# A two-pass feed-forward and windowed-attention kernel: unit 2, the first output rows and attention row 3 one slot earlier, values in three buffers

## The diff under test

`LATE` puts down 34 behind `scores(1, 1)` in attention slot 1, where it stood in slot 2. Unit 2 takes its statistics, power and normalization one slot earlier, and unit 7 takes its columns, logits, routing and combine one slot later. The first output rows (`Y_ROWS` of unit 0), the statistics and the normalization of attention row 0 move one slot earlier; on PE `combine_to_columns` now stands behind the downs, columns and logits of a first-pass slot, and the waits on p1 follow the new order. The output rows of unit 3 and the whole chain of attention row 3 (statistics to values) move one slot earlier, the values of row 3 by two, and those of row 2 by one; `v_one` has three buffers, so `v_rows(a)` waits for the weighted values of row a - 2. On ACT `copy_y(3)` stands behind the exponentials of its slot, and `columns_hi(0)` ahead of `weights_hi(1)`; on DVE `add_ffn` stands ahead of `sum_logits` and `attention_layernorm`.

```diff
--- before.py
+++ after.py
@@ -65,15 +65,15 @@
 LATE_SLOTS = [(FFN1, s) for s in range(PASS, SLOTS)]
-LATE = {(ATTN, 0): (31, 32), (ATTN, 1): (33,), (ATTN, 2): (34, 35)}
-
-
-X_STATS = {(FFN1, 13): 2, (FFN1, 17): 3, (ATTN, 10): 4, (ATTN, 16): 5, (FFN2, 8): 6, (FFN2, 16): 7}
-X_POW = {(FFN1, 14): 2, (FFN1, 18): 3, (ATTN, 11): 4, (ATTN, 17): 5, (FFN2, 9): 6, (FFN2, 17): 7}
-X_NORM = {(FFN1, 15): 2, (FFN1, 19): 3, (ATTN, 11): 4, (FFN2, 1): 5, (FFN2, 10): 6, (FFN2, 18): 7}
-X_COLUMNS = {(FFN1, 1): 1, (FFN1, 15): 2, (FFN1, 20): 3, (ATTN, 12): 4, (FFN2, 2): 5, (FFN2, 11): 6, (FFN2, 19): 7}
-X_LO = {(FFN1, 2): 1, (FFN1, 16): 2, (FFN1, 21): 3, (ATTN, 13): 4, (FFN2, 3): 5, (FFN2, 12): 6, (FFN2, 20): 7}
-LOGITS = {(FFN1, 3): 1, (FFN1, 16): 2, (FFN1, 21): 3, (ATTN, 13): 4, (FFN2, 3): 5, (FFN2, 12): 6, (FFN2, 20): 7}
+LATE = {(ATTN, 0): (31, 32), (ATTN, 1): (33, 34), (ATTN, 2): (35,)}
+
+
+X_STATS = {(FFN1, 12): 2, (FFN1, 17): 3, (ATTN, 10): 4, (ATTN, 16): 5, (FFN2, 8): 6, (FFN2, 16): 7}
+X_POW = {(FFN1, 13): 2, (FFN1, 18): 3, (ATTN, 11): 4, (ATTN, 17): 5, (FFN2, 9): 6, (FFN2, 17): 7}
+X_NORM = {(FFN1, 14): 2, (FFN1, 19): 3, (ATTN, 11): 4, (FFN2, 1): 5, (FFN2, 10): 6, (FFN2, 18): 7}
+X_COLUMNS = {(FFN1, 1): 1, (FFN1, 15): 2, (FFN1, 20): 3, (ATTN, 12): 4, (FFN2, 2): 5, (FFN2, 11): 6, (FFN2, 20): 7}
+X_LO = {(FFN1, 2): 1, (FFN1, 16): 2, (FFN1, 21): 3, (ATTN, 13): 4, (FFN2, 3): 5, (FFN2, 12): 6, (FFN2, 21): 7}
+LOGITS = {(FFN1, 3): 1, (FFN1, 16): 2, (FFN1, 21): 3, (ATTN, 13): 4, (FFN2, 3): 5, (FFN2, 12): 6, (FFN2, 21): 7}
 ROUTE_STEPS = 18
 ROUTE = {(FFN1, 0): (0, 0, 3), (FFN1, 1): (0, 3, 5), (FFN1, 2): (0, 5, 7), (FFN1, 3): (0, 7, 9), (FFN1, 4): (0, 9, 11),
          (FFN1, 5): (0, 11, 13), (FFN1, 6): (0, 13, 18),
@@ -82,22 +82,22 @@
          (FFN1, 17): (2, 0, 4), (FFN1, 18): (2, 4, 8), (FFN1, 19): (2, 8, 13), (FFN1, 20): (2, 13, 18),
          (FFN1, 22): (3, 0, 4), (FFN1, 23): (3, 4, 8), (FFN1, 24): (3, 8, 13), (FFN1, 25): (3, 13, 18),
          (ATTN, 14): (4, 0, 5), (ATTN, 15): (4, 5, 10), (ATTN, 16): (4, 10, 14), (ATTN, 17): (4, 14, 18)}
-for _kind, _first, _runs in ((FFN2, 4, (5,)), (FFN2, 13, (6,)), (FFN2, 21, (7,))):
+for _kind, _first, _runs in ((FFN2, 4, (5,)), (FFN2, 13, (6,)), (FFN2, 22, (7,))):
     for _j, _r in enumerate(_runs):
         for _i, (_a, _b) in enumerate(((0, 4), (4, 7), (7, 10), (10, 13), (13, 18))):
             ROUTE[(_kind, _first + CH * _j + _i)] = (_r, _a, _b)
 COMB = {(FFN1, 7): 0, (FFN1, 14): 1, (FFN1, 21): 2, (FFN1, 26): 3, (FFN2, 0): 4, (FFN2, 10): 5, (FFN2, 19): 6,
-        (FFN2, 27): 7}
-Y_COPY = {(FFN1, 20): 0, (FFN1, 24): 1, (FFN1, 33): 2, (ATTN, 3): 3, (FFN2, 15): 4, (FFN2, 24): 5, (FFN2, 33): 6}
-Y_ROWS = {(FFN1, 22): 0, (FFN1, 25): 1, (FFN1, 34): 2, (ATTN, 4): 3, (FFN2, 16): 4, (FFN2, 25): 5, (FFN2, 34): 6}
-
-XA_STATS = {(FFN1, 23): 0, (FFN1, 27): 1, (ATTN, 0): 2, (ATTN, 4): 3}
-XA_NORM = {(FFN1, 24): 0, (FFN1, 28): 1, (ATTN, 1): 2, (ATTN, 5): 3}
-XA_COLUMNS = {(FFN1, 26): 0, (FFN1, 30): 1, (ATTN, 3): 2, (ATTN, 7): 3}
-Q_PROJ = {(FFN1, 27): 0, (FFN1, 31): 1, (ATTN, 4): 2, (ATTN, 8): 3}
-KV_PROJ = {(FFN1, 28): 0, (FFN1, 32): 1, (ATTN, 4): 2, (ATTN, 8): 3}
-K_LO = {(FFN1, 28): 0, (FFN1, 32): 1, (ATTN, 5): 2, (ATTN, 9): 3}
-V_ROWS = {(FFN1, 29): 0, (FFN1, 34): 1, (ATTN, 6): 2, (ATTN, 10): 3}
+        (FFN2, 28): 7}
+Y_COPY = {(FFN1, 20): 0, (FFN1, 24): 1, (FFN1, 33): 2, (ATTN, 2): 3, (FFN2, 15): 4, (FFN2, 24): 5, (FFN2, 33): 6}
+Y_ROWS = {(FFN1, 21): 0, (FFN1, 25): 1, (FFN1, 34): 2, (ATTN, 3): 3, (FFN2, 16): 4, (FFN2, 25): 5, (FFN2, 34): 6}
+
+XA_STATS = {(FFN1, 22): 0, (FFN1, 27): 1, (ATTN, 0): 2, (ATTN, 3): 3}
+XA_NORM = {(FFN1, 23): 0, (FFN1, 28): 1, (ATTN, 1): 2, (ATTN, 4): 3}
+XA_COLUMNS = {(FFN1, 26): 0, (FFN1, 30): 1, (ATTN, 3): 2, (ATTN, 6): 3}
+Q_PROJ = {(FFN1, 27): 0, (FFN1, 31): 1, (ATTN, 4): 2, (ATTN, 7): 3}
+KV_PROJ = {(FFN1, 28): 0, (FFN1, 32): 1, (ATTN, 4): 2, (ATTN, 7): 3}
+K_LO = {(FFN1, 28): 0, (FFN1, 32): 1, (ATTN, 5): 2, (ATTN, 8): 3}
+V_ROWS = {(FFN1, 29): 0, (FFN1, 34): 1, (ATTN, 5): 2, (ATTN, 8): 3}
 Q_SPREAD = {(FFN1, 33): (0, 0), (FFN1, 35): (0, 1), (ATTN, 2): (1, 0), (ATTN, 4): (1, 1), (ATTN, 7): (2, 0),
             (ATTN, 8): (2, 1), (ATTN, 11): (3, 0), (ATTN, 12): (3, 1)}
 BIAS = {(FFN1, 32): 0, (FFN1, 30): 1, (ATTN, 3): 2, (ATTN, 9): 3}
@@ -187,7 +187,7 @@
         q_hi, q_lo = sb("q_hi", [P, SEQ], F32R), sb("q_lo", [P, SEQ], F32R)
         k_hi, k_lo = sb("k_hi", [HD, SEQ], F32R), sb("k_lo", [HD, SEQ], F32R)
         v_cols = sb("v_cols", [64, KROW])
-        v_one = sb("v_one", [P, 2, B64, 32])
+        v_one = sb("v_one", [P, 3, B64, 32])
         q_stage = sb("q_stage", [4 * PARTS, 4, SEQ], F32R)
         q_rep = sb("q_rep", [P, 2, B32 // 2, 4, 32], F32R)
         k_diag = sb("k_diag", [P, 2, B32 // 2, 4, W32], F32R)
@@ -616,8 +616,8 @@
             weights_hi(0)
             act.wait_ge(x_in[0], 16)
             normalize(0)
+            columns_hi(0)
             weights_hi(1)
-            columns_hi(0)
             weights_hi(2)
             normalize(1)
             logits_lo(0)
@@ -631,7 +631,7 @@
                     silu(n)
                 if slot in X_NORM and kind != ATTN:
                     normalize(X_NORM[slot])
-                if slot in Y_COPY:
+                if slot in Y_COPY and kind != ATTN:
                     copy_y(Y_COPY[slot])
                 if slot in XA_COLUMNS:
                     attention_columns(XA_COLUMNS[slot])
@@ -650,6 +650,8 @@
                 if kind == ATTN and 0 <= t - 2 < NG:
                     exps(t - 2, 2)
                     exps(t - 2, 3)
+                if slot in Y_COPY and kind == ATTN:
+                    copy_y(Y_COPY[slot])
                 if kind == ATTN and 0 <= t - 3 < NG:
                     copy_o(t - 3)
                 if kind == ATTN and 0 <= t - 4 < NG:
@@ -809,8 +811,8 @@
             def v_rows(a):
                 dve.wait_ge(v_psum, a + 1)
-                wait(dve, pv_psum, G4 * (a - 1))
-                dve.tensor_copy(v_one[:, a % 2, :, 0:HD], p0[:, 0:B64 * 32].rearrange("p (i d) -> p i d", d=32)
+                wait(dve, pv_psum, G4 * (a - 2))
+                dve.tensor_copy(v_one[:, a % 3, :, 0:HD], p0[:, 0:B64 * 32].rearrange("p (i d) -> p i d", d=32)
                                 [:, :, 0:HD]).then_inc(v_done, 1)
             def negated_max(n, h):
@@ -889,14 +891,14 @@
                     negated_max(t, 0)
                 if slot in X_STATS and kind != ATTN:
                     layernorm(X_STATS[slot])
+                if slot in Y_ROWS:
+                    add_ffn(Y_ROWS[slot])
                 if slot in LOGITS and kind != ATTN:
                     sum_logits(LOGITS[slot])
                 if slot == (FFN1, 18):
                     attention_weights_lo()
                 if slot in XA_STATS and kind != ATTN:
                     attention_layernorm(XA_STATS[slot])
-                if slot in Y_ROWS:
-                    add_ffn(Y_ROWS[slot])
                 if slot in XA_COLUMNS:
                     attention_columns_lo(XA_COLUMNS[slot])
                 if slot in Q_PROJ:
@@ -967,8 +969,8 @@
             def combine_to_columns(r):
                 pe.wait_ge(route_step, ROUTE_STEPS * (r + 1))
-                if r in (1, 2):
-                    pe.wait_ge(comb_t_done, r)
+                if r == 1:
+                    pe.wait_ge(comb_t_done, 1)
                 elif r == 4:
                     pe.wait_ge(logits_done, 5)
                 elif r == 5:
@@ -1023,9 +1025,7 @@
             def y_to_rows(u):
                 pe.wait_ge(y_copied, u + 1)
-                if u == 0:
-                    pe.wait_ge(comb_t_done, 3)
-                elif u in (1, 3):
+                if u == 3:
                     pe.wait_ge(x_added, u)
                 else:
                     pe.wait_ge(comb_t_done, u + 2)
@@ -1104,7 +1104,7 @@
                     if g == 0:
                         pe.wait_ge(v_done, a + 1)
                 for j in range(4):
-                    ins = pe.matmul(pY[32 * j:32 * j + 32, 0, 256 * b:256 * (b + 1)], v_one[:, a % 2, 2 * g + b],
+                    ins = pe.matmul(pY[32 * j:32 * j + 32, 0, 256 * b:256 * (b + 1)], v_one[:, a % 3, 2 * g + b],
                                     probs[:, n % 2, 2 * b + j // 2, 256 * (j % 2):256 * (j % 2 + 1)],
                                     start=True, stop=True)
                 if b == 1:
@@ -1154,7 +1154,7 @@
                     logits(LOGITS[slot])
                 if slot in Y_ROWS:
                     y_to_rows(Y_ROWS[slot])
-                if slot in COMB and kind != ATTN:
+                if slot in COMB and kind == FFN2:
                     combine_to_columns(COMB[slot])
                 if slot in XA_COLUMNS:
                     attention_to_columns(XA_COLUMNS[slot])
@@ -1166,6 +1166,8 @@
                     columns(X_COLUMNS[slot])
                 if slot in LOGITS and kind == FFN1:
                     logits(LOGITS[slot])
+                if slot in COMB and kind == FFN1:
```

(1 more changed line is left out.)

## The computation

```python
x = L0_attn_x                                  # (4, 512, 128) f32
x = x + 0.5 * ffn(layernorm(x))
x = x + attention(layernorm(x))
x = x + 0.5 * ffn(layernorm(x))

def ffn(x):                                    # 16 routed experts and a shared one
    combine = gate(x)                          # grouped top 4 of 16, scaled, dense (n, 16)
    inter = silu(x @ w_gate[e]) * (x @ w_up[e])
    return sum_e combine[:, e] * (inter @ w_down[e]) + shared(x)

def attention(x):                              # 16 heads of 8, one k and v, window +-32
    q, k, v = x @ Wq.T, x @ Wk.T, x @ Wv.T
    p = softmax(where(abs(i - j) <= 32, q @ k.T / sqrt(8), -1e30))
    return (p @ v) @ Wf.T + bf
```

## Baseline

| | us |
|---|---|
| median of 3 runs | 297.64 |
| lowest, highest | 293.15, 300.12 |
| profiled execution | 298.31 |
| its span, first to last instruction | 296.5 |
| mean granted clock of TensorE, share of full speed | 0.983 |

### Its profile

How to read it: one execution, slowest core, us unless ns; L and a number is a source line. 1 busy time by engine, 2 the same in 40 slices (tenths; PEclk the granted TensorE clock), 3 DMA queues, 4 the chain that set the end, 5 groups by cost and what they waited for, 6 DMA issues and landing times.

```text
span 296.5 us, 4515 instructions
## 1 busy us (share of the span) xinstructions
PE 271.3 (92%) x1316; PEld 177.3 (60%) x1316; DVE 188.7 (64%) x564; ACT 150.8 (51%) x281; POOL 120.2 (41%) x108
## 2 busy tenths in 40 slices
PE   8998979988999996989898689998999998999995
PEld 3676756555667653566566356556666565666662
DVE  4778955976864456577577357854695895793231
ACT  4775456335334512776586547786635625633220
POOL 5500384841999176413401200005323823651940
PEclk9999999999999998999999879999999999999999
DMA  6800896593538596265956811107101800803611
GB/s 193 258 4 7 259 170 193 173 123 104 185 99 304 127 217 155 64 167 141 157 153 152 134 34 53 36 7 216 67 3 32 256 22 21 269 15 115 208 39 35
DMA packets 44689, 36.82 MB, mean 124 GB/s; under 512 B 19744, under 2 KB 33144, under 8 KB 44664
## 3 DMA queue, kind: packets, MB, share of 16 engines
q1 hardware_dynamic: 43384, 36.39, 46.6%
q10 hardware_dynamic: 1280, 0.13, 0.4%
HBM read 31.71 MB, written 4.84 MB: 123 GB/s over the span
## 4 chain that ended last, share of the span: by engine, by line
PE 52%; DVE 12%; DMA 12%; issue 10%; ACT 8%; POOL 3%; SPq 2%; ACTq 0%; DVEq 0%; POOLq 0%
PE pY L1021 15%; PE pU L1094 4%; PE pU L941 3%; PE pG L941 3%; DVE neg_max L822 3%; PE pU L943 3%; PE pU L942 3%; PE pG L943 3%; PE pG L942 3%; PE pY L1107 3%; DMA q_t<-q_dram 3%; PE pG L1079 3%; POOL ring L473 2%; DMA c_all<-comb_dram 2%; DMA q_t<-max_t 2%
## 5 line engine op out<-in xcount | busy, mean ns | idle before, releaser
L473 POOL TENSOR_TENSOR ring<-ring,c_all 128x512 f32<-128x512 f32 x57 | 71.9, 1284 | 69.3 <-DMA c_all<-comb_dram 59.4
L785 DVE TENSOR_TENSOR ring<-ring,pU 128x512 f32<-128x512 f32 x64 | 43.7, 682 | 39.4 <-PE pU L943 28.2
L548 ACT ACTIVATE ring<-pG 128x512 f32<-128x512 f32 x64 | 37.9, 597 | 60.0 <-PE pG L943 59.7
L1021 PE MATMUL pY<-ring,wd_sb 128*128 128x512 f32 x128 | 64.7, 601 | 0.0
L941 PE MATMUL pG<-xt_hi,wg_hi 128*128 128x512 f32 x72 | 46.4, 644 | 1.9 <-ACT ring L548 1.8
L584 ACT ACTIVATE probs<-pU 128x512 f32<-128x512 f32 x64 | 34.8, 598 | 18.3 <-PE pU L1094 17.3
L822 DVE TENSOR_REDUCE neg_max<-pG 128x8 fp32r<-128x768 f32 x32 | 30.6, 956 | 13.2 <-PE pG L1079 13.1
L458 POOL TENSOR_TENSOR rstd<-var_eps,half 128x4 f32<-128x4 f32 x8 | 8.1, 1010 | 62.1 <-DVE var_eps L689 62.1
L941 PE MATMUL pU<-xt_hi,wu_hi 128*128 128x512 f32 x72 | 29.0, 403 | 0.9 <-DVE probs L785 0.5
L943 PE MATMUL pG<-xt_lo,wg_hi 128*128 128x512 f32 x72 | 28.4, 395 | 0.0
L1021 PEld LDWEIGHTS pY<-ring,wd_sb 128*128 128x128 f32 x128 | 23.4, 191 | 8.2 <-issue 5.0
(11 more groups left out here) (135 smaller groups left out, 442.3 us busy)
## 6 DMA issues: line engine op xcount, KB each, us to landing
c_all<-comb_dram SPq DMA_DIRECT2D x64, 256.0 KB, 4.5
q_stage<-q_dram SPq DMA_DIRECT2D x16, 192.0 KB
q_t<-q_dram SPq DMA_DIRECT2D x16, 192.0 KB
k_diag<-k_dram SPq DMA_DIRECT2D x32, 72.0 KB
q_dram<-q_hi SPq DMA_DIRECT2D x8, 256.0 KB, 3.9
X<-x SPq DMA_DIRECT2D x4, 256.0 KB, 4.5
q_t<-qrows_dram SPq DMA_DIRECT2D x2, 512.0 KB
q_dram<-q_lo SPq DMA_DIRECT2D x4, 256.0 KB, 4.3
```

What stands on the lines that cost most here:

```text
L473: pool.tensor_tensor(ring_at(n), ring_at(n), c_all[:, n % CH], ALU.mult)\
L548: act.activation(ring_at(n), pG[:, n % 2], ACT.Silu).then_inc(silu_done, 1)
L785: dve.tensor_tensor(ring_at(n), ring_at(n), pU[:, n % 2], ALU.mult).then_inc(gu_done, 1)
L1021: pe.matmul(pY[:, u % 2], wd_sb[:, D * e:D * (e + 1)], ring_at(n), start=e == 0, stop=e == CH - 1)\
```

## A guess before measuring

PE's fixed work plus its idle stretches, with half-speed time, was taken to bound the kernel. The terms 0.2 + 0.2 + 1.2 + 0.9 - 0.7 + 0 + 1.3 = 3.1 us, against 297.64, gave 294.5 us, range 289.0 to 300.0.

## Timing with the edit

Run time went down by 1.2%.

The changed kernel takes 292.85 us (median of 20 runs, 288.94 to 294.68), the kernel before 297.41 us (median of 20, 293.15 to 304.62): a ratio of 0.988 with a 95% interval of 0.985 to 0.992, so 3.5 us less (2.5 to 4.6). The forecast was 294.5 us.

What follows compares the result with a forecast made beforehand.

Steps and rivals of the forecast that it cites:

- Start: At the start, columns_hi(0) first on ACT passes two weight casts: gain 0.2 us (0 to 0.6).
- Unit 2: Wait for normalized rows: statistics move ahead of one gu, but hids queue behind rstd on POOL; gain 0.2 us.
- rstd from 38.21 - 0.64 = 37.57: On POOL in slot 13: rstd_of(2) starts 0.64 us earlier, half of a 1.28 us gu.
- First output rows: PE's waits for unit 2's combine and p1: 1.9 us gained, 0.7 lost at late hids; gain 1.2 (0.6 to 1.9).
- Late downs and unit 3's output rows: Attention slots 1 to 3: down(34) fills an idle stretch, y_to_rows(3) waits for copy_y(3); gain 0.9 us (0 to 2.5).
- With one stretch left, no drop of the clock should follow: Around attention slot 2: filling the second idle stretch avoids half speed, worth up to 1.65 us.
- Row 3 earlier: Slot 12: SP's in-order list, released by PE's key scores, holds row 3's stores, so earlier projections gain 0 us.
- rival of a freed slot: Slot 12: row 3's own readiness counts, so another 6.2 us vanish, giving 288.3 us; chance 0.17.
- max_rows(5): Slot 7: this small transfer is issued amid row 2's loads, so PE waits 0.7 us (0 to 2.7).
- rival of a full 7.8 us: Slot 7: max_rows(5) takes 7.8 us, PE waits 2.7 and half speed follows, giving 299.9 us; chance 0.16.
- a forecast from that rule alone: Slot 7: the small transfer on ACT's queue isn't held up, wait 0, giving 293.8 us; chance 0.12.
- Unit 7: Slot 19: columns move behind the next chunk, so the wait for normalized rows goes; gain 1.3 us (1.0 to 1.5).

Runs made afterwards that it cites:

- run of unit 2 alone: Kernel before, with only unit 2's statistics, rstd and normalization one slot earlier: 297.37 us, ratio 0.997.
- the edit of SP's list: Changed kernel with store_q(3) issued ahead of load_q_t(8), store_k(3) and load_q_stage(3) ahead of load_q_t(9): 290.88 us, ratio 0.987.
- the attention part: Kernel before, with only row 3's chain and its output rows earlier, three buffers of values, and late downs 2, 2, 1: 295.83 us, ratio 1.001.
- the kernel with row 3 back: Changed kernel with attention row 3's chain (statistics to value rows) in the slots of before: 291.22 us, ratio 0.989; again 292.08 us, 0.988.

## Looking back

### Why the prediction was right, and which of its terms were not

**What bounds it.** PE's idle time and half-speed time, as stated; every gain whose place was found is a wait of PE that went.

**Start, 0.2 us (0 to 0.6): measured about 0.65**, the mean to `silu(0)` over six executions of the old code (15.16) and seven of the new (14.51). That is the upper bound, the length of the copy that comes 0.60 us earlier; the value taken was too low. No run has this edit alone.

**Unit 2, 0.2 us (1.5 to -1.0): measured 1.0.** The queue on POOL behaves as worked out: rstd first, then the hids, and PE waits for a hid. The step that was mis-sized is "rstd from 38.21 - 0.64 = 37.57". Counted from the combine transposes of unit 0 (26.23 and 26.49 us), `rstd_of(2)` starts 1.47 us earlier in the run of unit 2 alone (38.21 and 37.00), and with 0.8 us more the rest of the working gives the measured 1.0. The 0.8 us is nearly all `r_sum_eps`, 0.91 us beside POOL's hids and 0.17 without them. So the hids behind rstd, which the prediction counted as a cost alone, also freed DVE. That they were a loss to be had back is refuted: with them ahead of it the stretch is 0.25 us longer, and `r_sum_eps` takes 0.89 again.

**First output rows, 1.2 us (0.6 to 1.9): measured 0.7.** From the table's means, 1.6 us are won up to `silu(24)` (31.27 to 29.67; forecast 1.9) and 0.9 lost behind it (32.27 to 33.15; forecast 0.7), the run of unit 2 alone left out. `hid(18)` behind the late combine is the step that was named for the loss: in the trace of after the downs of slot 24 wait 0.29 us for it, and the four take 2.26 us instead of 1.88.

**Late downs and unit 3's output rows, 0.9 us: wrong.** down(34) is worth 0.03 us at a clock that stays up, and the half-speed stretch that it was to remove came and went without it. The step that failed reads "With one stretch left, no drop of the clock should follow": the profile of before had been read as if this code always brought that drop. The cost named against it, `y_to_rows(3)` behind the exponentials, is there with 0.82 us.

**Row 3 earlier, 0 us: the mechanism is confirmed, the size open.** SP's stores follow `load_q_t(8)` and `load_q_t(9)` at the same distance as before, PE still waits for `k_diag`, and the edit of SP's list shows both that the order held row 3 and that, once it doesn't, the transfers do. That PE arrives sooner and waits longer is seen too: in executions with no half speed before it, `scores(11, 0)` comes 49.0 to 49.9 us after DVE's first maximum in four profiles of the new code, and 50.4 to 50.7 in three of the old. What follows hangs on the burst. Where it took 10.9 and 11.2 us in the new code, `scores(12, 0)` comes at 58.0 and 57.4 us, as in the old (57.3 to 57.9); where it took 8.6 and 8.8, at 54.9 and 55.0. With row 3 in its old slots and SP's list unchanged one burst of seven was short, with row 3 early two of four; why it is short or long stays open. By the executions at full clock the attention part is worth some 1 us, where the prediction took 0 for the stall. The rival of a freed slot, at 6.2 us, did not come.

**max_rows(5), -0.7 us (0 to -2.7): waits of 1.05 and 0.56 us, but not an added cost.** The transfer took 5.19 us in the first profile; the rival of a full 7.8 us did not come. In the kernel before, PE already waited for `max_rows(6)` one slot later, and the prediction did not set this off; its timeline:

```profile
147.34 0.71 PE L1094 MATMUL pU<-q_t,k_t 97*128 97x512 f32 x2 [0.98 <-DMA q_t<-max_t]
```

In both profiles of the changed kernel that wait is gone: it has moved by a slot, for about nothing. The Trainium skill, page DMA: Bandwidth & Descriptors, section Queues, rings and completion order, has each DMA engine take turns between queues packet by packet, by which a small transfer of another queue should pass. The same 8 KB took 2.62 us ahead of the burst and 6.58 in it, so the measurement decides against a forecast from that rule alone.

**Unit 7, 1.3 us (1.0 to 1.5): measured 1.5** (68.6 to 67.1, `silu(48)` to the end), alone and in the whole change. No loss from POOL's later hids is seen.

Sum of the measured terms without attention: 0.65 + 1.0 + 0.7 + 1.5 = 3.85 us, beside the 3.5 (2.5 to 4.6) of the timed runs. At full clock the kernel with row 3 back is 3.8 us (one execution) and 4.0 us (three) below the kernel before of its set, and the changed kernel 4.9 (two); so about 1 us is left for row 3's slots, an estimate from few executions. The forecast's 3.1 us came near by terms that cancel, which is luck: 0.9 for late downs that isn't there and 0.5 too much for the first rows, against 1.25 too little for the start and unit 2, 0.2 for unit 7 and 0.7 for a wait that only moved. The 5.4 us between the two first profiles (296.5 and 291.1) are more than this, since the one had 10.2 us at half speed in attention and the other 6.8.

### What to carry to other kernels

Before a stretch at half speed is credited to a piece of code, look at a second execution of the same code; here two profiles of one code differed by 4 us in attention, by half speed and by the length of a burst. A chain of loads and stores in one in-order queue is not sped up by making its data earlier: first see what stands ahead of it in the queue, and then whether the transfers behind it fit, since a burst that is moved only chooses another victim. And look at how long the same instruction takes beside another engine's work: here a small step of DVE that grew beside POOL's hids was most of a gain that the forecast missed.

### What the runs showed of the hardware

Over the executions of the table the clock spent between 0 and 10.2 us at 1.2 GHz in the attention stretch, in slots 2 to 4 or in slots 11 and 12. Idle time does not decide it alone: in the run of unit 2 alone two idle stretches of 1.01 and 1.05 us, and at slot 12 one of 1.81, left PE at 2.4 GHz. In the changed kernel it fell within the wait at slot 12 in one profile and not at all in the other. The windows of the run of unit 2 alone, around its wait at slot 12 and behind it:

```profile
164.00:168.00 4.00, 2.19 (x22) 1.08 (x22) 2.28 (x5) 3.18 (x8) 2.02 (x2) 1.00 0.93 153
168.00:174.00 6.00, 5.51 (x44) 3.98 (x45) 3.31 (x7) 4.06 (x9) 0.00 (x0) 1.00 0.48 90
```

Before the clock fell PE had worked 1.39 of 3.5 us in the kernel before, and none of 3.70 around the fall in the changed kernel's first profile; in the two executions without a fall it had worked 2.19 and 2.34 of 4.00. In price, 6.8 us at half speed made slots 0 to 13 of the old code 2.9 us longer (66.7 against 63.78). The other surprise is the burst: the 16 DMA engines are 92 to 93% busy at 140 to 170 GB/s around slot 12, and the same transfers then took 8.6 to 8.9 us in three profiles and 10.4 to 11.2 in eight. The third is that DVE's `r_sum_eps`, 128x4 in and out, takes 0.17 us by itself and 0.89 to 1.28 beside a hid on POOL, to the hid's end within 0.03 us.
